# Attention probabilities computed with keys on partitions, a row of minima as two more rows of the product, and row sums from tiles added on GpSimd

## The chip, the cores and the metric

One Trainium2 chip, 8 cores, one program; each core computes its part of the output alone. The time is device microseconds of the slowest core. The engines are named as in the profile: PE (TensorE; PEld its weight loads), DVE (VectorE), ACT (ScalarE), POOL (GpSimd), SP (SyncE, which issues most DMAs). SBUF is the on-chip memory of 128 partitions; PSUM has eight banks of 128 x 512 fp32 that PE writes.

## The reference, cut to what matters

After a bidirectional scan and a layer norm (not touched by the change), four layers of causal attention and a mixture of experts (MoE). SEQ is 1024, the width 128, 16 heads of 64 on 4 groups of keys and values, 8 experts of which two count.

```python
for l in range(4):
    h = _rms(x, ln1_w[l])
    q, k, v = h @ wq[l], h @ wk[l], h @ wv[l]          # heads of 64; rope on q and k
    scores = einsum('bhqd,bhkd->bhqk', q, k) / sqrt(64) + causal_bias
    attn = softmax(scores, axis=-1)
    x = clip(x + einsum('bhqk,bhkd->bhqd', attn, v) @ wo[l], -100, 100)
    h = _rms(x, ln2_w[l])
    for e in range(8):                                 # comb: weights of the best two experts
        out += comb[..., e:e+1] * ((silu(h @ wg[e]) * (h @ wu[e])) @ wd[e])
    x = clip(x + out, -100, 100)
```

## The kernel before, in words

The program is a table of slots (SLOTS). A slot holds at most one piece of main work and some side work, and every engine runs `for k in range(NS)` over the table, with its own part of slot k in a fixed order. Semaphores order the engines among each other; on one engine nothing overtakes.

Main work of a full layer is 128 *units* and then 32 *gu* slots (gate and up products of the MoE, one half of an expert for 512 tokens). A unit is one head and one tile of 128 queries. Four units with the same keys and queries' tile make a *quad*: a full layer has 32, of which 16 have 1 to 4 key tiles (nk), in slots 0 to 63 (the short half), and 16 have 5 to 8, in slots 64 to 127 (the long half). The last layer computes a part of the tokens only: eight quads with nk 4 or 8. Together there are 416 units, 104 quads and 480 pairs of quad and key tile, 144 in each full layer.

For a unit PE computes scores with queries on partitions: two float32r products into ps_s, q by k_hi (L1877) and q by k_lo (L1878), since k is held as a high and a low part. Scores carry the opposite sign. DVE adds the mask and takes the minimum of a row (L1469). ACT computes exp(minimum - score) with the row's sum as a by-product (L1070). Probabilities now have queries on partitions, and the product with values wants keys there: PE transposes them tile by tile (L1894, 1920 in all) into ps_t, ACT copies these to prob_t (L1047). For a quad, PE computes the product with the values (L1917), DVE takes reciprocals of the sums and widens them (L1479, L1482), PE transposes them (L1904), ACT copies them (L1056), and DVE multiplies (L1493). The stages of a unit lie apart by slots:

```python
LAG_RECIP, LAG_T, LAG_SPREAD, LAG_PV, LAG_O, LAG_DOWN = 1, 3, 3, 5, 6, 2
```

Side work stands in slots by a table of numbers (POSITIONS): the products for q and k with rope on DVE (L651, L655, L1441, L1456 and others), v, the output product wo (L1844), norm, its transposes (tr) and the router (rt). For the MoE, PE computes gate and up as three float32r products each (L1786 to L1788), ACT the silu (L1084), DVE the product of both (L1506), PE the down product (L1952), ACT scales it by the router's weight (L1098), and POOL adds it to x (L864). ACT and DVE split each expert's weights into a high and a low part ahead of it (L1124, L1580). SP issues the rope's swaps of halves as DMAs of 64 KB (L736).

## Time and profile before

| | us |
|---|---|
| median of two timed runs | 1360.15 (1360.03 to 1360.27) |
| profiled execution | 1367.49 |
| its span, slowest core (core 6) | 1365.8, mean granted TensorE clock 0.957 |
| median of cores 0 to 3, of cores 4 to 7 | 1356.2 at 0.975, 1363.5 at 0.959 |

| engine | busy us | share of the span | instructions |
|---|---|---|---|
| PE | 1244.5 | 91% | 8163 |
| DVE | 955.5 | 70% | 2345 |
| ACT | 984.2 | 72% | 2453 |
| POOL | 123.8 | 9% | 136 |

The share of busy time is a mean over stages that differ. On the slowest core layer 0 begins its first unit at 137.1 us, its long half at 236.1 and its MoE at 408.2; layer 1 follows at 499.0, 593.7 and 766.4, layer 2 at 857.1, 951.9 and 1125.6, the last layer from 1233.4 to the end. The chain of work that ended last runs over PE for 58% of the span, DVE 17%, time without a visible wait 15%, ACT 7%.

### The profile page before, as it was taken

The numbers are of one execution on the slowest core, as the hardware profiler recorded it, in microseconds if no ns is written. First come the engines' busy times: TensorE is split into PE (matmuls) and PEld (weight loads), VectorE is DVE, ScalarE is ACT, GpSimd is POOL, SyncE is SP. The second block draws the span as 40 slices with busy tenths as digits, with TensorE's granted clock in tenths as the row PEclk, the third lists the DMA queues.
The fourth block names the chain that finished last, engine by engine and source line by source line (L and its number), as shares of the span: only waits on it lengthen the run. The fifth ranks groups of instructions, "written<-read, shape, count | busy, mean of one in ns | idle before, by whom it ended". The sixth has DMA issues, their size and how long they took to land.

```text
span 1365.8 us, 25404 instructions; the slowest of 8 cores (1354.2 to 1365.8 us)
## 1 busy us (share of the span) xinstructions
PE 1244.5 (91%) x8163; PEld 988.4 (72%) x8163; DVE 955.5 (70%) x2345; ACT 984.2 (72%) x2453; POOL 123.8 (9%) x136
## 2 busy tenths in 40 slices
PE   8895999999999988989999999899999999988987
PEld 4763777777778866677777788667777778876766
DVE  6676888876644698897675367898876644557844
ACT  4643888878775778888787567888878874657854
POOL 2341000000002220000000032100000001220001
PEclk9785789999999999999999999999999999989997
DMA  4002121101001231110010013221101001121101
GB/s 128 2 1 90 46 56 45 31 20 30 13 18 43 64 99 43 48 46 18 19 29 10 29 55 88 64 56 45 27 20 24 24 13 44 49 75 39 44 12 28
DMA packets 36225, 55.85 MB, mean 41 GB/s; under 512 B 7808, under 2 KB 17024, under 8 KB 35584
## 3 DMA queue, kind: packets, MB, share of 16 engines
q1 hardware_dynamic: 36096, 54.23, 14.7%
q8 instruction: 69, 1.13, 0.3%
q14 instruction: 60, 0.49, 0.1%
HBM read 32.05 MB, written 0.13 MB: 24 GB/s over the span
## 4 chain that ended last, share of the span: by engine, by line
PE 58%; DVE 17%; issue 15%; ACT 7%; DMA 1%; SPq 1%; POOL 1%; ACTq 0%; DVEq 0%; POOLq 0%
PE ps_o L1917 13%; PE ps_t L1894 10%; PE ps_s L1877 7%; PE ps_s L1878 5%; PE ps_t L1952 4%; PE ps_s L1786 3%; ACT arena L1070 3%; PE ps_s L1788 3%; PE ps_s L1787 3%; DVE ps_s L1469 3%; PE ps_o L1844 2%; DVE qs L1456 2%; DVE arena L1189 2%; DVE arena L655 1%; DVE arena L1441 1%
## 5 line engine op out<-in xcount | busy, mean ns | idle before, releaser
L1469 DVE CUSTOM_DVE_ANT_0 ps_s<-ps_s,masks 128x1024 f32<-128x1024 f32 (+7 forms) x416 | 320.6, 783 | 93.0 <-PE ps_s L1878 91.9
L1047 ACT ACTIVATE arena<-ps_t 128x512 f32<-128x512 f32 (+3 forms) x624 | 294.4, 516 | 108.0 <-PE ps_t L1894 107.2
L1070 ACT ACTIVATE arena<-ps_s,negmax 128x1024 f32<-128x1024 f32 (+7 forms) x416 | 321.8, 774 | 39.0 <-DVE negmax L1469 36.2
L1894 PE MATMUL ps_t<-ident,arena 128*128 128x128 f32 x1920 | 284.4, 277 | 8.0 <-ACT arena L1047 3.6
L1877 PE MATMUL ps_s<-k_hi,qs 128*128 128x512 f32 (+2 forms) x624 | 243.8, 394 | 24.8 <-ACT arena L1070 20.4
L1894 PEld LDWEIGHTS ps_t<-ident,arena 128*128 128x128 f32 x1920 | 223.8, 142 | 52.2 <-issue 30.0
L1917 PE MATMUL ps_o<-arena 128*64 128x256 f32 x1920 | 232.1, 387 | 5.5 <-issue 5.2
L1878 PE MATMUL ps_s<-k_lo,qs 128*128 128x512 f32 (+2 forms) x624 | 215.0, 354 | 0.0
L1917 PEld LDWEIGHTS ps_o<-arena 128*64 128x64 f32 x1920 | 132.3, 137 | 77.9 <-issue 23.0
L1877 PEld LDWEIGHTS ps_s<-k_hi,qs 128*128 128x128 f32 x624 | 119.9, 192 | 71.0 <-issue 49.9
L1506 DVE TENSOR_TENSOR arena<-arena,ps_s 128x512 f32<-128x512 f32 (+1 forms) x112 | 72.4, 647 | 97.1 <-ACT arena L1084 92.9
L1878 PEld LDWEIGHTS ps_s<-k_lo,qs 128*128 128x128 f32 x624 | 120.2, 193 | 12.5
L864 POOL TENSOR_TENSOR x<-x,arena 128x512 f32<-128x512 f32 x48 | 62.8, 1308 | 644.6 <-ACT arena L1098 644.6
L1084 ACT ACTIVATE arena<-ps_s 128x512 f32<-128x512 f32 (+1 forms) x112 | 63.3, 570 | 61.8 <-PE ps_s L1788 61.5
L1786 PE MATMUL ps_s<-h_hi,wg_hi 128*128 128x512 f32 (+1 forms) x224 | 92.1, 411 | 16.0 <-DVE wg_lo L1580 9.0
L1952 PEld LDWEIGHTS ps_t<-arena 128*128 128x128 f32 x832 | 101.1, 192 | 5.1 <-DVE arena L1506 1.2
L1952 PE MATMUL ps_t<-arena 128*128 128x128 f32 x832 | 102.6, 276 | 0.2
L1493 DVE TENSOR_TENSOR arena<-ps_o,r_out 128x256 f32<-128x256 f32 x104 | 44.0, 423 | 75.2 <-PE ps_o L1917 58.4
L1098 ACT ACTIVATE arena<-ps_t,comb 128x128 f32<-128x128 f32 x208 | 59.7, 368 | 48.1 <-PE ps_t L1952 48.1
L1070 ACT ACTIVATION_READ_ACCUMULATOR arena<-ps_s,negmax 128x1 f32 x416 | 93.1, 224 | 0.0
L1788 PE MATMUL ps_s<-h_hi,wg_lo 128*128 128x512 f32 (+1 forms) x224 | 86.4, 386 | 0.0
L1787 PE MATMUL ps_s<-h_lo,wg_hi 128*128 128x512 f32 (+1 forms) x224 | 86.3, 385 | 0.0
(216 smaller groups left out, 1770.8 us busy)
## 6 DMA issues: line engine op xcount, KB each, us to landing
arena<-arena SPq DMA_DIRECT2D x328, 64.0 KB, 2.0
arena<-w_gate_up SPq DMA_DIRECT2D x56, 256.0 KB, 2.6
wqkv<-w_attn SPq DMA_DIRECT2D x28, 192.0 KB, 2.4
arena<-w_down SPq DMA_DIRECT2D x4, 1024.0 KB, 5.9
wo<-w_o SPq DMA_DIRECT2D x28, 128.0 KB, 2.1
wlay<-w_layer SPq DMA_DIRECT2D x4, 133.0 KB, 4.6
hT<-u_feat SPq DMA_DIRECT2D x2, 256.0 KB, 4.4
x<-u_tok SPq DMA_DIRECT2D x1, 512.0 KB, 6.4
```

Source lines behind the costliest of these rows:

```text
L1047: act.activation(prob_t[:, quad, p, hh, k0:k1, :], ps_t[:, ch % 2, 0:(k1 - k0) * P].rearrange("p (k n) -> p k n", n=P), ACT.Copy).then_inc ...
L1070: act.activation(prob[:, n % R_PROB, 0:w], scores_of(n, 0, w), ACT.Exp, scale=-1.0, bias=negmax[:, n % R_ROW:n % R_ROW + 1], accum_out=row ...
L1469: dve.tensor_tensor_reduce(out=scores_of(n, 0, w), in0=scores_of(n, 0, w), in1=mask, scale=1.0, scalar=3e38, op0=ALU.add, op1=ALU.min, acc ...
L1506: dve.tensor_tensor(a_t[:, yi % 2, fh, 0:n], sg[:, m % 2, 0:n], bank(m % 2 * 2 + 1)[:, 0:n], ALU.mult)\
L1786: pe.matmul(dst, w_hi, hi, start=True, stop=False)
L1787: pe.matmul(dst, w_hi, lo, start=False, stop=False)
L1788: return pe.matmul(dst, w_lo, hi, start=False, stop=True)
L1877: pe.matmul(dst, q, k_hi[:, g, k0 * P:k0 * P + w], start=True, stop=False)
L1878: ins = pe.matmul(dst, q, k_lo[:, g, k0 * P:k0 * P + w], start=False, stop=True)
L1894: ins = pe.transpose(ps_t[:, ch % 2, k % CT * P:(k % CT + 1) * P], prob[:, n % R_PROB, k * P:(k + 1) * P], ident[:, :])
L1917: ins = pe.matmul(head_rows(j)[hh * HD:(hh + 1) * HD], v_all[:, kt, g * HD:(g + 1) * HD], prob_t[:, j % 2, :, hh, kt, :], start=(kt == 0), ...
L1952: ins = pe.matmul(bank(4 + yi % 2)[:, t * P:(t + 1) * P], a_t[:, yi % 2, fh, t * P:(t + 1) * P], wd[:, e, fh * P:(fh + 1) * P], start=(fh ...
```

## The change

Scores are computed twice. With queries on partitions there is now only q by k_hi, for the minimum of each row (a part of at most 512 keys at a time, in three banks). DVE casts the four minima of a quad to a bf16 high and low part (cast_minima), PE moves them into two rows by a product with the identity (minima_row), and ACT copies these to rows 64 and 65 of b_ring (row_out). Rows 0 to 63 of b_ring are the queries, copied by two DMAs per quad from ACT's queue. For each key tile of a quad (a *step*) PE then computes scores with keys on partitions for all four heads at once: k_hi by the queries, and k_lo, with two rows of -1 below it, by b_ring, which subtracts the minima. A masked tile (the diagonal one; four per quad in the last layer) gets the mask as a third product. The two banks of steps alternate.

```python
dst = bank_of(("st", n)).rearrange("p (h n) -> p h n", n=P)
pe.matmul(dst, k_hi[:, g, keys], qs[:, query_slot(l, g, c), :, queries], start=True, stop=False)
ins = pe.matmul(dst, k_lo[0:KB, g, keys], b_ring[0:KB, j % R_B, :, :], start=False, stop=tile is None)
if tile is not None:
    ins = pe.matmul(dst, ident_b[:, :], mask_t[:, tile, :].unsqueeze(1).to_broadcast([P, REP, P]),
                    start=False, stop=True)
```

ACT takes the exponential of each step, 128x512, into a ring of eight tiles, and PE multiplies them with the values as they are. POOL adds the tiles of a quad (add_tile, 376 adds in all), PE multiplies the total by ones (row_sums), and ACT turns the sums into reciprocals by Ln and Exp. 1920 transposes with their 624 copies, 624 products by k_lo, and the reciprocal, copy, transposes and copy of each quad are gone. Table loads of ACT are placed by hand (activate). The slots of wo, norm, tr and rt are worked out from the end of a quad: norm, tr and rt of a full layer's short half stand in slots 77, 79 and 83 (before 74, 76, 81), of its long half in 139, 141 and 144 (136, 139, 141). The MoE's banks change: gates use banks 0 to 3, down products 3 and 4 are shared with steps and rows.

The new functions of POOL and ACT, then the order within a slot on ACT and on PE:

```diff
+def add_tile(n):
+    j, kt = STEPS[n]
+    pool.wait_ge(s_e, n + 1)
+    if kt == 1 and j >= R_ACC:
+        pool.wait_ge(s_sum, j - R_ACC + 1)
+    if kt > 1:
+        pool.wait_ge(s_acc, adds_until(n) - 1)
+    total = acc[:, j % R_ACC, :]
+    pool.tensor_tensor(total, probabilities(n - 1) if kt == 1 else total, probabilities(n), ALU.add)\
+        .then_inc(s_acc, 1)
...
+def row_out(j):
+    act.wait_ge(s_row, j + 1)
+    if j >= R_B:
+        act.wait_ge(s_sk, steps_until(j - R_B))
+    activate(b_ring[HD:KB, j % R_B, :, :], bank_of(("row", j))[HD:KB, :].rearrange(
+        "p (h n) -> p h n", n=P), ACT.Copy).then_inc(s_rowo, 1)
...
+def exponentials(n):
+    act.wait_ge(s_sk, n + 1)
+    if n >= R_P:
+        act.wait_ge(s_pv, n - R_P + 1)
+        act.wait_ge(s_acc, adds_until(min(n - R_P + 1, n - 1)))
+    activate(probabilities(n), bank_of(("st", n)), ACT.Exp, scale=-1.0).then_inc(s_e, 1)
...
+def reciprocals(j):
+    act.wait_ge(s_sum, j + 1)
...
+    activate(out_, outputs_of(j, 1), ACT.Ln)\
+        .then_inc(s_ln, 1)
+    act.wait_ge(s_ln, j + 1)
+    activate(out_, out_, ACT.Exp, scale=-1.0).then_inc(s_rw, 1)
...
 for k in range(NS):
...
     if main_at(k, "gu"):
         gate(GU[main_at(k, "gu")])
-    u = main_at(k - LAG_T, "unit")
-    if u:
-        transposed_out(UNIT[u])
+    for j in standing(B_SLOT, k):
...
+        for h in range(2):
+            act.dma_start(b_ring[0:HD, j % R_B, h::2, :].bitcast(F32),
+                         qs[h * HD:(h + 1) * HD, b, h::2, cols].bitcast(F32))\
+                .then_inc(s_b[j % R_B], 16)
+    for n in standing(STEP_SLOT, k):
+        exponentials(n)
+    for j in standing(SUM_SLOT, k):
+        reciprocals(j)
...
+    for j in standing(ROW_SLOT, k):
+        row_out(j)
...
 for k in range(NS):
     if main_at(k, "gu"):
         gate_up(GU[main_at(k, "gu")])
+    for n in scored_at(k):
+        scores(n)
+    for n in standing(STEP_SLOT, k):
+        transposed_scores(n)
+    for j in standing(SUM_SLOT, k):
+        row_sums(j)
+    for n in standing(PV_SLOT, k):
+        times_values(n)
+    for j in standing(ROW_SLOT, k):
+        minima_row(j)
```

The order of PE in the long half, before: two units of a quad with eight key tiles (ps_s scores, ps_t transposes of the unit three slots earlier; "x6" is six in a row).

```order
L1877 MATMUL ps_s<-k_hi,qs 128x512
L1878 MATMUL ps_s<-k_lo,qs 128x512
L1877 MATMUL ps_s<-k_hi,qs 128x512
L1878 MATMUL ps_s<-k_lo,qs 128x512
L1894 MATMUL ps_t<-ident,arena 128x128 x6
L1904 MATMUL ps_o<-ident,r_wide 128x128 x2
```

The same engine at such a quad after the change: L2032 are the scores for the minima, L2056 and L2057 the two products of a step (its bank is called ps_t or ps_s), L2059 the mask, L2082 the row sums, L2072 the values, L2041 the minima.

```order
L2082 MATMUL ps_o<-arena,ones_s 64x256 x2
L2072 MATMUL ps_t<-arena 64x256 x4
L2032 MATMUL ps_s<-k_hi,qs 128x512 x2
L2056 MATMUL ps_t<-qs,k_hi 128x512
L2057 MATMUL ps_t<-b_ring,k_lo 128x512
L2059 MATMUL ps_t<-mask_t,ident_b 128x512
L2072 MATMUL ps_t<-arena 64x256 x2
L2041 MATMUL ps_s<-ident_b,negb 66x128 x4
L2032 MATMUL ps_s<-k_hi,qs 128x512 x2
L2056 MATMUL ps_t<-qs,k_hi 128x512
```

Between two units' scores now stand one or two steps and the values of earlier steps, spread over the slots, where before a unit's transposes stood and, once a quad, all its values.

The order of ACT at the start of a layer's MoE, before: L1084 are gates, L1047 copies of the last transposed tiles, and there is one table load.

```order
L1070 ACTIVATE arena,rowsum<-ps_s,negmax 128x640
L1084 ACT_TABLE_LOAD
L1084 ACTIVATE arena<-ps_s 128x512
L1047 ACTIVATE arena<-ps_t 128x512
L1047 ACTIVATE arena<-ps_t 128x128
L1084 ACTIVATE arena<-ps_s 128x512
L1047 ACTIVATE arena<-ps_t 128x512
```

After the change (every activation has the line L1034 of activate; behind the first load of a pair stands a gate, behind the second an exponential, and r_out is Ln or Exp of row sums):

```order
L1032 ACT_TABLE_LOAD
L1034 ACTIVATE arena<-ps_s 128x512
L1032 ACT_TABLE_LOAD
L1034 ACTIVATE arena<-ps_t 128x512
L1034 ACTIVATE arena<-ps_s 128x512
L1034 ACTIVATE r_out<-ps_o 128x256
L1034 ACTIVATE r_out<-r_out 128x256
L1032 ACT_TABLE_LOAD
L1034 ACTIVATE arena<-ps_s 128x512
L1032 ACT_TABLE_LOAD
L1034 ACTIVATE arena<-ps_t 128x512
```

The exponentials and reciprocals of the last quads stand between the gates, with a table load at each change. The whole program has 60 table loads, before 17.

The order of POOL over layer 0's attention, before: roots of norms (L813), then the MoE's adds (L864).

```order
L848 TENSOR_TENSOR arena<-arena 128x256
L813 TENSOR_TENSOR rstd<-var,neg_half 128x2 x6
L813 TENSOR_TENSOR rstd<-var,neg_half 128x4 x3
L864 TENSOR_TENSOR x<-x,arena 128x512 x3
L813 TENSOR_TENSOR rstd<-var,neg_half 128x4
```

And after (L945 are the roots, L1008 the adds of tiles, L996 the MoE's):

```order
L945 TENSOR_TENSOR rstd<-var,neg_half 128x2 x6
L945 TENSOR_TENSOR rstd<-var,neg_half 128x4 x2
L1008 TENSOR_TENSOR arena<-arena 128x512 x34
L945 TENSOR_TENSOR rstd<-var,neg_half 128x4
L1008 TENSOR_TENSOR arena<-arena 128x512 x75
L996 TENSOR_TENSOR x<-x,arena 128x512
L1008 TENSOR_TENSOR arena<-arena 128x512 x2
```

The root of the norm behind the short half now stands behind 34 adds, and 75 more follow it.

## Rows read from the trace of the kernel before

All are of core 6, the slowest.

**Rows 1.** Windows: stretch, us, busy time (instructions) of PE, PEld, DVE, ACT, POOL, then clock.

```profile
137.10:236.10 99.00, 91.89 (x575) 71.59 (x574) 85.09 (x254) 82.98 (x249) 1.38 (x1) 0.87 0.19 49
499.00:593.70 94.70, 83.39 (x576) 64.64 (x575) 82.23 (x246) 82.45 (x251) 3.57 (x3) 1.00 0.19 53
593.70:766.40 172.70, 165.00 (x1182) 129.63 (x1180) 119.59 (x269) 136.95 (x308) 1.01 (x1) 1.00 0.09 23
766.40:857.10 90.70, 87.08 (x545) 74.39 (x543) 57.02 (x122) 56.74 (x135) 20.58 (x16) 1.00 0.23 64
```

**Rows 2.** Waits of layer 1's long half: total us, times, longest.

```profile
ACT arena L1047 <- PE ps_t L1894: 30.1, 16, 2.8
DVE ps_s L1469 <- PE ps_s L1878: 25.6, 44, 1.1
PEld ps_s L1877 <- issue: 13.7, 30, 1.3
```

**Rows 3.** Timeline of PE in layer 0's long half: start, us, instructions in a row.

```profile
332.12 0.40 PE L1877 MATMUL ps_s<-k_hi,qs 128*128 128x512 f32 x1
332.36 0.39 PE L1878 MATMUL ps_s<-k_lo,qs 128*128 128x512 f32 x1
...
332.94 1.04 PE L1894 MATMUL ps_t<-ident,arena 128*128 128x128 f32 x8
333.90 2.81 PE L1917 MATMUL ps_o<-arena 128*64 128x256 f32 x24
```

**Rows 4.** Timeline of ACT at the start of layer 1's MoE.

```profile
764.58 1.28 ACT L1084 ACT_TABLE_LOAD   x1
766.38 0.60 ACT L1084 ACTIVATE arena<-ps_s 128x512 f32<-128x512 f32 x1 [0.51 <-PE ps_s L1788]
...
771.26 0.60 ACT L1084 ACTIVATE arena<-ps_s 128x512 f32<-128x512 f32 x1 [3.62 <-PE ps_s L1788]
```

**Rows 5.** The page's groups: count, busy us, mean ns, idle time before and its end.

```profile
L1047 ACT ACTIVATE arena<-ps_t 128x512 f32<-128x512 f32 (+3 forms) x624 | 294.4, 516 | 108.0 <-PE ps_t L1894 107.2
L1070 ACT ACTIVATE arena<-ps_s,negmax 128x1024 f32<-128x1024 f32 (+7 forms) x416 | 321.8, 774 | 39.0 <-DVE negmax L1469 36.2
L864 POOL TENSOR_TENSOR x<-x,arena 128x512 f32<-128x512 f32 x48 | 62.8, 1308 | 644.6 <-ACT arena L1098 644.6
```

**Rows 6.** Groups of DVE in layer 1's long half.

```profile
L1469 DVE CUSTOM_DVE_ANT_0 ps_s<-ps_s,masks 128x768 f32<-128x768 f32 (+3 forms) x64 | 66.0, 1031 | 25.9 <-PE ps_s L1878 25.6 <-DVE pe_ L1519 0.2
L1469 DVE DVE_READ_ACCUMULATOR2_ANT negmax<- 128x1 f32 x64 | 9.0, 141 | 0.0
L1456 DVE TENSOR_TENSOR qs<-arena,qs 64x512 fp32r<-64x512 f32 x12 | 8.2, 687 | 0.3
...
L651 DVE TENSOR_TENSOR arena<-arena,cos_t 128x512 f32<-128x512 f32 x8 | 5.5, 687 | 0.0
```

**Rows 7.** Timeline of POOL in layer 0's MoE.

```profile
480.72 1.30 POOL L864 TENSOR_TENSOR x<-x,arena 128x512 f32<-128x512 f32 x1 [4.66 <-ACT arena L1098]
```

**Rows 8.** Timeline of DVE at the same time.

```profile
481.03 1.54 DVE L651 TENSOR_TENSOR arena<-arena,cos_t 128x512 f32<-128x512 f32 x1
```

**Rows 9.** A group of ACT in layer 1's long half.

```profile
L1056 ACT ACTIVATE r_out<-ps_o 128x256 f32<-128x256 f32 x16 | 6.5, 406 | 0.0
```

**Rows 10.** Timeline of SP's queue: four DMA issues in a row.

```profile
680.64 2.42 SPq L736 DMA_DIRECT2D arena<-arena  x4
```

**Rows 11.** A group of DVE in layer 1's short half.

```profile
L1456 DVE TENSOR_TENSOR qs<-arena,qs 64x512 fp32r<-64x512 f32 x16 | 12.1, 755 | 1.0 <-ACT qs L1035 0.7
```

**Rows 12.** Timeline of ACT in layer 1's MoE, from its ninth gate.

```profile
792.02 0.60 ACT L1084 ACTIVATE arena<-ps_s 128x512 f32<-128x512 f32 x1 [1.52 <-PE ps_s L1788]
...
795.20 1.14 ACT L1098 ACTIVATE arena<-ps_t,comb 128x128 f32<-128x128 f32 x4 [1.19 <-PE ps_t L1952]
796.22 0.65 ACT L1124 ACTIVATE wg_hi<-arena 128x512 fp32r<-128x512 f32 x1
```

**Rows 13.** Timeline of ACT as layer 1's first exponential follows layer 0's MoE.

```profile
498.78 1.27 ACT L1035 ACTIVATE qs<-arena 64x512 fp32r<-64x512 f32 x2
500.07 1.28 ACT L1070 ACT_TABLE_LOAD   x1
501.36 0.47 ACT L1070 ACTIVATE arena<-ps_s,negmax 128x256 f32<-128x256 f32 x1
```

More of the change, by code:

```diff
@@ L1 @@
+import itertools
+from collections import namedtuple
 from contextlib import ExitStack
@@ L176, in make_schedule, with after @@
                     lags[ev] = lag
-    return slots, lags, first
-SLOTS, LAGS, FIRST = make_schedule()
+    steps = place_steps([at for at, _, _ in quads], [nk for _, nk, _ in quads])
+    def after(k, ev):
+        while slots[k]["side"] is not None:
+            k += 1
+        stand(k, "side", ev)
+        return k
+    for l in range(LAYERS):
+        for c in range(1 if l == LAST else NCH):
+            outputs = {}
+            for (_, _, block), at in zip(quads, steps.sum):
+                if block[0] == l and block[2] == c:
+                    outputs[block] = at
+            for l_, g, c_ in outputs:
+                k = after(outputs[l_, g, c_] + WO_AFTER, ("wo", l_, g, c_))
+            stand(k + 1, "norm", (l, 1, c))
+            k = after(k + 3, ("tr", l, 1, c))
+            after(k + 3, ("rt", l, c))
+    return slots, lags, first, steps
+SLOTS, LAGS, FIRST, STEPS_PLACED = make_schedule()
 NS = len(SLOTS)
@@ L204, with steps_until, adds_until, standing @@
 UNITS, GUS, ITEMS = list(UNIT), list(GU), list(ITEM)
+NQ = len(UNITS) // 4
+QUAD_SLOT = [UNIT_SLOT[4 * j] for j in range(NQ)]
+NK = [UNITS[4 * j][6] for j in range(NQ)]
+STEPS = STEPS_PLACED.steps
+STEP = {step: n for n, step in enumerate(STEPS)}
+B_SLOT, ROW_SLOT, STEP_SLOT, PV_SLOT, SUM_SLOT = STEPS_PLACED[1:]
+def steps_until(j):
+    return STEP[j, NK[j] - 1] + 1
+def adds_until(n):
+    return sum(kt > 0 for _, kt in STEPS[:n + 1])
+def standing(slots, k):
+    return [n for n, at in enumerate(slots) if at == k]
@@ L939, in _ @@
                 act.wait_ge(s_z, i + 1)
[L940 removed]
+                activate(gates[:, 2 * i:2 * i + 2, :], bank(i).rearrange("p (t d) -> p t d", t=2), ACT.Silu)\
                     .then_inc(s_zs, 1)
@@ L1106, in router_exp @@
                 act.wait_ge(s_rv, ROUTER[ev] * N_RV + 1)
-                act.activation(pe_[:, tiles, :], pe_[:, tiles, :], ACT.Exp).then_inc(s_re, 1)
+                activate(pe_[:, tiles, :], pe_[:, tiles, :], ACT.Exp).then_inc(s_re, 1)
             def qk_high(i):
@@ L1854, in fill_side, with free @@
                 ins.then_inc(s_side, 1)
+            def free(use):
+                for kind, n in BANKS[use][1]:
+                    pe.wait_ge({"min": s_m, "st": s_e, "out": s_oe, "row": s_rowo, "down": s_yw, "half": s_a}[kind], n + 1)
             def scores(n):
```

476 lines of the change are left out of this document (250 added, 226 removed), and 18 rows, old and new, of tables (POSITIONS, POSITIONS_LAST).

## The prediction

> **What bounds the kernel now.** I cut the span of the slowest core into stages first, at the first instruction of each half of an attention block and at the first gate of each mixture-of-experts (MoE) stage. A full layer is 94.7 us of short quads (one to four key tiles), 172.7 us of long quads (five to eight) and 90.7 us of MoE [rows 1]. In the long half PE is busy 165.0 of 172.7 us, ACT 137, DVE 120: PE sets the pace, and ACT's and DVE's long waits there are waits for PE [rows 2]. The short half is another case. Layer 0 runs it at a granted clock of 0.87 and takes 99.0 us, layer 1 at 1.00 takes 94.7, so a clock 13% lower costs 4.5%; PE, DVE and ACT are all busy for 82 to 83 us [rows 1]. There no single engine is the bound, and DVE and ACT lie as near to it as PE. POOL is idle in all of attention (1.0 of 172.7 us) [rows 1].
>
> **PE.** Start to start a float32r matmul 128x512 takes 0.24 us, a transpose 1.04/8 = 0.13, a record of the values product 2.81/24 = 0.117, so one key tile of a quad (four records) 0.47 [rows 3]. A quad of eight key tiles costs before: 16 score matmuls 3.8, 32 transposes 4.2, values 3.7, two spreads 0.3, together 12.0 us. After: 8 score matmuls for the minima 1.9, 8 steps of two matmuls 3.8, one mask matmul 0.24, values 3.7, row sums four records 0.47, four minima matmuls 66x128 at 0.07 to 0.13, 0.4: 10.6 us. So -1.4; with five key tiles (the second score part is two tiles wide) I get 8.1 and 7.3, -0.8. The mean is -1.1 us, times 16 quads -18 us for a long half. A quad of one key tile costs 0.3 more than before (mask, sums, row), one of four 0.3 less: nothing over a short half.
>
> **What takes some of that back in the long half.** After the minima row of a quad, PE has one unit's scores (0.5 us) before the first step, which waits for ACT to copy the row: 0.60 us for 512 columns [rows 4], and up to one exponential of 0.60 before it. That is 0.2 to 0.7 us, 16 times; I take 0.35, +6 us. The second loss is between POOL and DVE. An add 128x512 takes 1.31 us [rows 5]; there are 88 in a long half (104 steps less 16), 115 us of about 160. The trace has a case of what they meet: an add from 480.72 to 482.02, and L651, 0.69 us elsewhere [rows 6], begun at 481.03, took 1.54 [rows 7, 8]; it ended 0.55 us after the add. DVE has 53 instructions with two SBUF operands in this stretch (the largest lines are [rows 6]) and gets 32 to 48 small ones for the cast of the minima. At a share of 0.7 and half an add (0.65) each waits 0.45 us: 24 + 16 = 40 us. DVE's own work stays near 120: the minimum goes from 75 us [rows 6] to about 80 in two parts, casts +7, reciprocal and copy -8. So DVE stands at 160 of 160, beside a PE at 154. I let 7 us of it reach PE; the bounds are 0 (all in DVE's idle 53 us) and 20. The long half: -18 + 6 + 7 = **-5** us, from -18 to +15.
>
> The Trainium skill ("SBUF — State Buffer", "Who interferes with whom") calls this an exclusive lock, held for a whole instruction, between GpSimd and DVE instructions with two SBUF inputs; the pair of rows 7 and 8 agrees, 0.69 us having become 1.54. By that rule alone, with nothing hidden, the long half would be at the +15 end.
>
> ACT is relieved there, from 137 to about 110 us: 104 exponentials of 0.60 [rows 4] in place of the exponentials with their sums and the copies of transposed tiles (774 and 516 ns, 416 and 624 times in all [rows 5]), then two activations of 0.41 [rows 9] and a row copy of 0.60 per quad, and two DMA issues, bounded by nothing and the 0.6 us that SP's swap of 64 KB takes (four in 2.42 us [rows 10]). ACT was not the bound there, so this gives nothing by itself.
>
> **The short half.** PE gains nothing. ACT falls from 82 to some 65 us. DVE (82 of 95 us) gains casts and loses the reciprocals, equal at 7 us, and now meets 24 adds of its own half and a few of the neighbouring one, 33 us of POOL work, a share of 0.35: some 60 instructions with two SBUF operands (the largest line is [rows 11]) and 32 casts wait 0.23 us each, +21 us on an engine with 12 us of idle time. I take **+8**: bounds are 0, if ACT's relief makes up for it, and +20, if DVE is the chain. The root of the norm in slot 77 also stands behind 34 adds in POOL's order; its own 1 us is what DVE waited for before, and a late quad adds one or two adds, 1 to 3 us, to who waits for it (norm, transposes, router): within the 8.
>
> **The head of the MoE.** The last exponentials of a layer now stand among the gates, and each change between exponential and gate is a table load of 1.28 us [rows 4]. I count in ACT's order, from the first such load to the ninth gate: 15 loads 19.2, nine gates 5.4, eight exponentials 4.8, three Ln/Exp pairs 2.4, one row 0.6, four weight copies at 0.65, 2.6, three groups of four scalings at 1.14, 3.4 (both [rows 12]): 38.4 us. Before, the first two gates are 4.88 us apart [rows 4], the ninth gate began 25.6 us after the first [rows 4, 12], and nine slots took some 28. PE needs for the nine slots 9 x 6 x 0.23 = 12.4, steps 4, values 4, sums 1.4, down projections 24 x 0.12 = 3: 25 us, under ACT's 38. The gates hold the banks of the next gate matmuls, so PE waits. **+10** us per layer, from +3 (if the loads fall where ACT waits anyway) to +19 (each on the path).
>
> The Trainium skill ("ScalarE: Activation LUTs", "What ACT_TABLE_LOAD costs") adds a drain of 1.38 us to each load, 2.66 us in all. The trace does not agree at 500 us, where the activation before ends at 500.05 and the one behind starts 0.01 us after the load [rows 13]; by the page's estimate the head would cost 21 us more, 30 in all.
>
> **Last layer.** Eight quads with 4 masks each: PE -0.7 for eight tiles, +0.4 for four, about -1 in all; row waits and the port +3; the tail after the last minimum has cast, row, copy, four steps, three adds in series (3.9), sum, Ln/Exp, about 9 us, as before. +4, from -6 to +15. Loads ahead of the first layer: two small ones and no new stall.
>
> **Sum.** (8 - 5 + 10) x 3 + 4 = +43 us. On the profiled span of 1365.8 us that is 1408.8, with the 1.7 us around it 1410.5; the median stands to the profiled execution as 1360.15 to 1367.49, which gives **1403 us**, 3% slower. Less than 2% (27 us) would not be told from no change.
>
> **Rivals.**
> 1. *PE keeps the pace everywhere* (faster). The waits on DVE stay in its idle time and the loads in ACT's; then a long half gains 15, the short one 2, the MoE head loses 2, the last layer gains 3: -(15 + 2 - 2) x 3 - 3 = -48, 1312 us. For it: ACT is relieved in both halves, and DVE itself waits 25.6 us for scores in a long half [rows 2], time in which it could wait for POOL instead. Against: DVE near 100%.
> 2. *Even.* PE's gain comes through in the long half (-15), the short half and the MoE head are as forecast: +3 x 3 + 4 = +13, 1373 us.
> 3. *POOL and DVE take turns.* If the adds and DVE's two-operand instructions are one chain (POOL 115 + DVE 37 + casts in a long half), the short half costs 20, the long one 10, the head 10, the last layer 7: +127, 1486 us. It decides once an add is late enough that the ring of eight probability tiles is full, so that ACT, then the two score banks, then PE wait. An eight-tile quad has 7 adds, 9.2 us, against PE's 10.6, so a stretch of 1.4 us per quad is enough.
> 4. *Loads cost twice.* If ACT drains at each change, which only a gap of 0.51 us behind one load could hide [rows 4], the 15 loads add up to 15 x 0.51 = 8 us by the row: +24 in all, 1427 us. The Trainium skill's figure for it, on the page named above, would give 1464 us.
>
> **How the numbers follow.** Forecast 0.40, rival 1 0.22, rival 2 0.21, rival 3 0.12, rival 4 0.05. Faster by over 2% is rival 1, 0.22; within 2% is rival 2 and the low edge of the forecast, 0.26; slower the rest, 0.52. The range leaves out about the lower half of rival 1 and the upper half of rival 3: 1312 to 1465 us. The likeliest case alone is 1385 to 1425.
>
> **What would show it.** Right: in the trace after, the long halves are a few us shorter at most, with DVE instructions on two SBUF operands near 1.1 us and PE waiting for b_ring's copy; the short halves are longer with DVE near 95%; at each MoE start some 15 table loads stand in the first 40 us, gates waiting behind them, and PE idle for its banks. Wrong: long halves near 155 us, DVE's idle time still above 30 us in them, or the loads in ACT's waits. A share of POOL above 0.9 in the long halves, with ACT waiting for adds, would mean rival 3.

## The result, and the profile after

The changed kernel takes **1615.95 us** (two runs, 1615.93 and 1615.96) against 1360.15. Some executions are in a slower state, in which the cores of one die are granted a lower clock; over the fast ones the ratio is 1.186, 95% interval 1.18 to 1.192, and all times below are of fast ones. The forecast was 1403, its range ended at 1465: the sign was right, the size was not.

The page after (core 4, span 1614.1 us): engines, the chain of work that ended last, and costly groups with count, busy us, mean ns, idle time before and its end.

```profile
PE 1378.1 (85%) x7331; PEld 888.5 (55%) x7331; DVE 1126.8 (70%) x2606; ACT 862.7 (53%) x1727; POOL 631.2 (39%) x516
PE 52%; DVE 27%; issue 10%; ACT 6%; POOL 3%; DMA 1%; ACTq 1%; SPq 1%; DVEq 0%; POOLq 0%
...
L1008 POOL TENSOR_TENSOR arena<-arena 128x512 f32<-128x512 f32 x376 | 506.6, 1348 | 591.9 <-ACT arena L1034 571.7
L2032 PE MATMUL ps_s<-k_hi,qs 128*128 128x512 f32 (+2 forms) x624 | 221.4, 422 | 88.2 <-DVE negmax L1631 65.5
```

832 fewer matmul records, but PE is busy for 134 us *more* than before. DVE's share of the chain went from 17% to 27%, and the scores for the minima (L2032) stood idle for 65.5 us behind DVE. No engine is near 100%.

Windows of layer 1 after, to be read beside [rows 1]: short half, long half, MoE; columns as there.

```profile
575.60:688.00 112.40, 96.96 (x535) 56.89 (x534) 96.40 (x249) 66.64 (x131) 35.38 (x26) 0.94 0.28 64
688.00:887.30 199.30, 179.00 (x950) 102.73 (x948) 155.34 (x346) 94.76 (x180) 110.57 (x82) 0.93 0.13 30
887.30:1002.70 115.40, 99.13 (x563) 79.72 (x561) 56.68 (x123) 80.18 (x154) 30.75 (x24) 0.96 0.18 49
```

The long half went from 172.7 to 199.3 us on these two cores, with PE busier (165.0 to 179.0), DVE busier (119.6 to 155.3) and the granted clock down from 1.00 to 0.93. Taken as a median over the eight cores and a mean over the three layers, the short half costs 17 us more, the long half 29, the MoE 25; the last attention costs 34.5 more.

Waits in the long half after, the counterpart of [rows 2] (total us, times, longest):

```profile
POOL arena L1008 <- ACT arena L1034: 82.1, 45, 15.5
...
PEld ps_s L2032 <- DVE negmax L1631: 22.7, 16, 4.3
PE ps_s L2032 <- DVE negmax L1631: 17.1, 11, 3.9
```

Before, DVE waited for PE; now PE also waits for DVE. POOL is busy for 110.6 of the 199.3 us and waits 82.1 of them for exponentials: it is not a saturated engine.

How one such wait comes about: POOL, DVE and PE (in this order) in the same microseconds of that half.

```profile
746.54 6.25 POOL L1008 TENSOR_TENSOR arena<-arena 128x512 f32<-128x512 f32 x4 [1.35 <-ACT arena L1034]
...
746.55 1.27 DVE L1643 TENSOR_TENSOR negmax<-negmax 128x4 f32<-128x4 f32 x1
747.85 0.17 DVE L1646 CAST negb<-negmax 128x4 bf16<-128x4 f32 x1
748.06 1.20 DVE L1649 TENSOR_TENSOR negb<-negmax,negb 128x4 bf16<-128x4 f32 x1
749.29 2.37 DVE L1615 TENSOR_TENSOR qs<-arena,qs 64x512 fp32r<-64x512 f32 x2
751.69 1.64 DVE L777 TENSOR_TENSOR arena<-arena,cos_t 128x512 f32<-128x512 f32 x1
...
753.80 0.69 DVE L1631 TENSOR_REDUCE negmax<-ps_s 128x1 f32<-128x512 f32 x1
...
750.49 0.50 PE L2032 MATMUL ps_s<-k_hi,qs 128*128 128x512 f32 x1
754.55 0.58 PE L2032 MATMUL ps_s<-k_hi,qs 128*128 128x256 f32 x1 [3.56 <-DVE negmax L1631]
754.93 0.63 PE L2056 MATMUL ps_t<-qs,k_hi 128*128 128x512 f32 x1
755.36 0.63 PE L2057 MATMUL ps_t<-b_ring,k_lo 66*128 66x512 f32 x1
```

Four adds run back to back. Into them fall two instructions of DVE on 512 numbers each (L1643 joins the minima of a unit's two parts, L1649 takes the low half of the minima), two subtractions for the low part of the queries (L1615) and a rope product (L777), and only then does DVE come to the next minimum. There are three banks for minima and a long unit needs two, so PE has no bank for its next part and stops for 3.56 us. Behind the stop a matmul starts every 0.43 us instead of 0.235: the granted clock is 0.50 from 755 to 760 us, the lower of its two levels.

### The profile page after: what moved, and what is told of

It is laid out like the page before. It is cut to its first block, busy times and chain, and to the rows that moved or that the text cites. A ratio compares the mean times of both kernels' runs of the same rounds, so it can differ in the third digit from the quotient of the medians.

```text
span 1614.1 us, 23954 instructions; the slowest of 8 cores (1598.5 to 1614.1 us)
## 1 busy us (share of the span) xinstructions
PE 1378.1 (85%) x7331; PEld 888.5 (55%) x7331; DVE 1126.8 (70%) x2606; ACT 862.7 (53%) x1727; POOL 631.2 (39%) x516
## 4 chain that ended last, share of the span: by engine, by line
PE 52%; DVE 27%; issue 10%; ACT 6%; POOL 3%; DMA 1%; ACTq 1%; SPq 1%; DVEq 0%; POOLq 0%
PE ps_s L2032 6%; PE ps_t L2072 6%; PE ps_o L2072 5%; DVE ps_s L1633 4%; DVE qs L1615 3%; PE ps_t L2056 3%; PE ps_o L2003 3%; PE ps_t L2108 3%; DVE negmax L1631 3%; PE ps_s L2056 3%; ACT arena L1034 3%; PE ps_t L2057 2%; PE ps_s L1945 2%; PE ps_s L2057 2%; DVE arena L781 2%
## 5 line engine op out<-in xcount | busy, mean ns | idle before, releaser
L1008 POOL TENSOR_TENSOR arena<-arena 128x512 f32<-128x512 f32 x376 | 506.6, 1348 | 591.9 <-ACT arena L1034 571.7
L1034 ACT ACTIVATE arena<-ps_s 128x512 f32<-128x512 f32 (+2 forms) x360 | 211.0, 588 | 185.7 <-PE ps_s L2057 91.6
L2032 PE MATMUL ps_s<-k_hi,qs 128*128 128x512 f32 (+2 forms) x624 | 221.4, 422 | 88.2 <-DVE negmax L1631 65.5
L1034 ACT ACTIVATE arena<-ps_t 128x512 f32<-128x512 f32 (+1 forms) x247 | 147.1, 596 | 178.3 <-PE ps_t L2057 110.1
L1633 DVE CUSTOM_DVE_ANT_0 ps_s<-ps_s,masks 128x512 f32<-128x512 f32 (+3 forms) x416 | 208.0, 509 | 23.2 <-PE ps_s L2032 22.2
L2032 PEld LDWEIGHTS ps_s<-k_hi,qs 128*128 128x128 f32 x624 | 111.4, 201 | 164.0 <-DVE negmax L1631 83.0
L1631 DVE TENSOR_REDUCE negmax<-ps_s 128x1 f32<-128x512 f32 x208 | 142.2, 684 | 73.8 <-PE ps_s L2032 73.2
L996 POOL TENSOR_TENSOR x<-x,arena 128x512 f32<-128x512 f32 x48 | 62.9, 1311 | 221.4 <-ACT arena L1034 221.4
L2072 PE MATMUL ps_t<-arena 128*64 128x256 f32 x948 | 147.1, 418 | 0.0
L2072 PE MATMUL ps_o<-arena 128*64 128x256 f32 x972 | 144.9, 400 | 0.0
L2056 PE MATMUL ps_t<-qs,k_hi 128*128 128x512 f32 x246 | 111.2, 452 | 15.2 <-issue 11.4
L2056 PE MATMUL ps_s<-qs,k_hi 128*128 128x512 f32 x234 | 106.3, 454 | 11.1 <-ACT b_ring L1034 7.0
L1615 DVE TENSOR_TENSOR qs<-arena,qs 64x512 fp32r<-64x512 f32 (+2 forms) x120 | 109.8, 915 | 3.4 <-ACT qs L1034 0.8
L2057 PE MATMUL ps_t<-b_ring,k_lo 66*128 66x512 f32 x246 | 103.1, 419 | 0.0
L2057 PE MATMUL ps_s<-b_ring,k_lo 66*128 66x512 f32 x234 | 98.7, 422 | 0.0
L1034 ACT ACTIVATE arena<-ps_o 128x512 f32<-128x512 f32 (+3 forms) x105 | 61.1, 582 | 65.8 <-PE ps_o L1947 41.0
L2072 PEld LDWEIGHTS ps_t<-arena 128*64 128x64 f32 x948 | 60.7, 145 | 59.8 <-issue 39.1
L1034 ACT ACTIVATE qs<-arena 64x512 fp32r<-64x512 f32 (+3 forms) x128 | 70.3, 559 | 42.7 <-DVE arena L1599 38.4
L2072 PEld LDWEIGHTS ps_o<-arena 128*64 128x64 f32 x972 | 59.6, 139 | 57.2 <-issue 37.3
```

The lines of the kernel that those rows point to most:

```text
L1008: pool.tensor_tensor(total, probabilities(n - 1) if kt == 1 else total, probabilities(n), ALU.add)\
L1034: return act.activation(out_, in_, function, **rest)
L1615: ins = dve.tensor_tensor(qs[other, b, 2 * p + h, dst], src[own], qs[own, b, 2 * p + h, dst].bitcast(F32), ALU.subtract)
L1631: dve.tensor_reduce(dst, src, AX.X, ALU.min).then_inc(s_m, 1)
L1633: dve.tensor_tensor_reduce(out=src, in0=src, in1=masks[:, SEQ - w:SEQ], scale=1.0, scalar=3e38, op0=ALU.add, op1=ALU.min, accum_out=dst).t ...
L2032: pe.matmul(bank_of(use)[:, 0:w], q, k_hi[:, g, k0 * P:k0 * P + w], start=True, stop=True)\
```

## The experiments

The question at first was whether the loss lies between POOL and DVE (the forecast's third rival, in a form of its own), in ACT's table loads, or in PE's own sequence. The table gives the us of the profiled execution as medians over the eight cores; halves and MoE are means over layers 0 to 2 (the MoE of layer 2 includes the start of the last layer). "All" is the span. Conclusions are drawn from these. The kernel before, run again beside them, came to medians of 1356 to 1357 us, so two or three us in the last column say nothing. Of each edit the main lines are shown.

| kernel | short | long | MoE | last attention | all |
|---|---|---|---|---|---|
| before | 96.4 | 171.7 | 96.2 | 100.4 | 1358.9 |
| after | 113.4 | 200.4 | 121.4 | 134.9 | 1606.4 |
| e1_no_adds | 107.8 | 177.0 | 121.1 | 126.2 | 1512.5 |
| e2_no_switch | 114.1 | 201.4 | 109.1 | 135.4 | 1573.0 |
| e3_no_adds_no_switch | 107.3 | 177.1 | 108.8 | 126.0 | 1471.9 |
| e4_before_adds | 104.8 | 180.6 | 96.2 | 101.3 | 1412.3 |
| e5_pairs | 110.2 | 174.1 | 107.6 | 126.2 | 1469.7 |
| e6_memsets | 108.2 | 181.2 | 121.2 | 132.6 | 1531.4 |
| e7_pairs_alone | 112.3 | 200.3 | 120.1 | 136.7 | 1599.7 |
| e8_no_sums | 107.2 | 171.0 | 106.6 | 121.9 | 1445.7 |
| e9_adds_no_sums | 112.8 | 195.7 | 121.6 | 131.4 | 1592.0 |
| e10_lags | 110.5 | 179.1 | 109.1 | 126.3 | 1488.5 |
| e11_lags_alone | 119.9 | 206.0 | 121.9 | 135.4 | 1642.4 |
| e12_cut | 105.7 | 177.0 | 108.5 | 127.8 | 1468.5 |
| e13_row_dmas_on_pool | 107.4 | 177.3 | 109.1 | 126.1 | 1479.3 |

**Adds, table loads, and both.** e1 leaves the adds out (the sums are taken of the identity), e2 takes Copy for Silu in the gates so that no table changes between gates and exponentials, e3 does both.

```diff
# e1
-                for n in standing(STEP_SLOT, k):
-                    if STEPS[n][1]:
-                        add_tile(n)
# e2
-                activate(sg[:, m % 2, 0:n], bank_of(("half", m))[:, 0:n], ACT.Silu).then_inc(s_sg, 1)
+                activate(sg[:, m % 2, 0:n], bank_of(("half", m))[:, 0:n], ACT.Copy).then_inc(s_sg, 1)
```

> The changed kernel with the 376 adds of GpSimd left out (the row sums are taken from the identity in place of the total, so the output is not the reference's; every matmul, exponential and DVE instruction stays). Theory A: the adds block DVE instructions with two SBUF operands, DVE then holds the three banks of the minima, PE idles and its clock falls; a long half should fall from 199 to about 175 us, a short one from 112 to about 98, the last layer by 15, the kernel to about 1465 us. Theory B: PE's own sequence (steps, sums, masks, more changes between kinds of matmul) and the extra DVE instructions are what is longer, and the adds lie beside it: 1595 us or more.

> The changed kernel with a copy in place of the silu in the gates (so the MoE's output is not the reference's), which needs no table: the loads between gates and exponentials go, all else stays. If the loads make the head of the MoE, 15 x 1.28 = 19 us of ACT per layer go and the MoE stage falls from 115 to about 100 us, the kernel by 45 to 60 us to about 1560. If the MoE is longer because the last steps, sums and the output product stand later, it stays within 10 us of 1616.

> Both at once: no adds on GpSimd and copies for the silus (two parts left out). If the two costs are separate the time is that of the changed kernel less both differences, about 1410 us; what then still stands above 1360 is PE's longer sequence and DVE's own additions. If they overlap, it is 20 us or more above that sum.

Measured: 1520.03, 1579.98 and 1478.52 us. Without the adds 94 us go: 23 of each long half, 6 of each short one, 9 of the last attention, nothing of the MoE. Without the loads 33 go, 12 of each MoE and nothing else. (e2 leaves 5 of the 60 loads. The trace before has 19, not 17, so e2 takes out 14 more than the change put in.) Both together give 134, so the two are separate costs that add up. And **113 us over the kernel before are left with neither**: 11 per short half, 5 per long half, 13 per MoE, 26 in the last attention.

How PE spent the span, in us, as medians over the cores: idle time, what the clock took (busy time by the share of the clock that was not granted, an estimate from the records), and the rest, PE's own work at full clock.

| kernel | idle | taken by the clock | PE's own work |
|---|---|---|---|
| before | 124 | 32 | 1203 |
| e3_no_adds_no_switch | 150 | 62 | 1261 |
| e1_no_adds | 177 | 72 | 1261 |
| after | 232 | 112 | 1263 |

So the adds cost 54 us of idle PE and 40 of clock, and next to no work of PE (after less e1). Of the 113 us that are left, 58 are PE's own work, 30 the clock and 25 idle time.

What the adds do to DVE: its groups in layer 1's long half, after, and the same groups without the adds.

```profile
L1615 DVE TENSOR_TENSOR qs<-arena,qs 64x512 fp32r<-64x512 f32 x12 | 13.9, 1157 | 0.3
L1643 DVE TENSOR_TENSOR negmax<-negmax 128x4 f32<-128x4 f32 x16 | 9.6, 600 | 0.5
L1649 DVE TENSOR_TENSOR negb<-negmax,negb 128x4 bf16<-128x4 f32 x16 | 8.9, 554 | 0.6
L777 DVE TENSOR_TENSOR arena<-arena,cos_t 128x512 f32<-128x512 f32 x8 | 7.5, 938 | 0.2
...
L1646 DVE CAST negb<-negmax 128x4 bf16<-128x4 f32 x15 | 4.7, 311 | 0.5
```

```profile
L1611 DVE TENSOR_TENSOR qs<-arena,qs 64x512 fp32r<-64x512 f32 x12 | 8.2, 686 | 0.3
L777 DVE TENSOR_TENSOR arena<-arena,cos_t 128x512 f32<-128x512 f32 x8 | 5.5, 690 | 0.2
L1645 DVE TENSOR_TENSOR negb<-negmax,negb 128x4 bf16<-128x4 f32 x16 | 2.7, 166 | 0.5
L1639 DVE TENSOR_TENSOR negmax<-negmax 128x4 f32<-128x4 f32 x15 | 2.4, 163 | 0.5
```

Each instruction with two SBUF operands takes 0.25 to 0.47 us longer; the forecast had 0.45. But the stage lost 23 us, not 7. Of these, 14 are idle PE and 9 the clock. In the rows of e3 (core 1) PE's own waits for the minima are 5.0 us of the long half, where after the change they were 17.1:

```profile
PE ps_s L2028 <- DVE negmax L1627: 5.0, 5, 1.3
```

**The adds in the kernel before.** e4 adds 672 adds of 128x256 to POOL there (0.81 us each, 541 us in all, 506.6 after the change), on arrays that nobody waits for before the last layer.

```diff
+                        pool.tensor_tensor(x_own[:, :, :].rearrange("p t d -> p (t d)"), cos_t[:, 0:OWN], sin_t[:, 0:OWN], ALU.add).then_inc(s_extra, 1)
```

> The kernel before with GpSimd work added and nothing else: for each quad of the three full layers twice (key tiles - 1) adds 128x256 of the two rope tables, 672 in all, each waiting for the exponentials of a unit, with a result that nobody reads until it is overwritten. Theory A by the lock alone: some 100 DVE instructions per layer wait 0.25 to 0.45 us, the short halves grow by 8 to 15 us, the long ones, with 53 us of idle DVE time and four banks, by 0 to 10: 1385 to 1430 us. If GpSimd's work beside DVE costs nothing, 1360 to 1367.

Measured: 1417.33. The cost is 53 us over the cores, 8 per short half and 9 per long half, 0 in the MoE. In a long half 176 such adds, 142 us of POOL, cost this kernel 9 us, where 81 of 1.35 us, 110 us, cost the changed one 23. Each of these adds is shorter and so holds DVE for less at a time; whether that or the order of the kernel before makes the difference was not isolated.

**Does POOL block by being busy, or by reading?** e6 puts a memset of 128x1536 (1.38 us) in the place of each add: POOL is as busy and in the same order, but reads nothing.

```diff
-                total = acc[:, j % R_ACC, :]
-                pool.tensor_tensor(total, probabilities(n - 1) if kt == 1 else total, probabilities(n), ALU.add)\
-                    .then_inc(s_acc, 1)
+                pool.memset(acc[:, :, :], 1.0).then_inc(s_acc, 1)
```

> The changed kernel with each add on GpSimd replaced by one memset 128x1536 of some 1.4 us that waits for and signals the same, reads nothing, and whose result nobody reads (row sums from the identity, so the output is not the reference's). If what costs is the exclusion between DVE instructions with two SBUF operands and GpSimd instructions that read SBUF, it is as without adds: 1505 to 1540 us, with DVE's durations normal. If it is the lateness of the sums (reciprocals, outputs, ring of tiles) or any work of GpSimd, it stays at 1590 us or more.

Measured: 1546.82. By the cores' medians 19 of the 94 us of the adds remain, 4 of 23 in a long half. Two groups of DVE over the whole run with memsets, and then without POOL's work (e1):

```profile
L1644 DVE CAST negb<-negmax 128x4 bf16<-128x4 f32 x104 | 66.4, 638 | 3.5
L777 DVE TENSOR_TENSOR arena<-arena,cos_t 128x512 f32<-128x512 f32 x80 | 58.3, 729 | 6.5 <-ACT arena L1032 5.3
```

```profile
L777 DVE TENSOR_TENSOR arena<-arena,cos_t 128x512 f32<-128x512 f32 x80 | 58.5, 731 | 6.5 <-ACT arena L1031 5.3
L1642 DVE CAST negb<-negmax 128x4 bf16<-128x4 f32 x104 | 17.9, 172 | 3.6
```

So most of the adds' price is their reading: the two-operand product is not held up by memsets (729 against 731 ns), while the one-operand cast is, 638 against 172 ns. Under the adds it was the products that suffered (690 to 938 ns) and the cast less (311). The Trainium skill ("SBUF — State Buffer", "Who interferes with whom") says just this: two-input DVE instructions contend with a GpSimd instruction that reads SBUF and not with one that only writes it, while copies and casts can take the shared pair of ports when their operands allow it. Both rows agree. In the full layers the run also shows that the order of POOL's work and the waits for it (ACT's for the ring of tiles, rival 3) are not what costs: they are the same here. The last attention is another case: there 6 of the adds' 9 us stay with memsets, so most of that price is not the reading; what it is was not followed up.

**PE's sequence of kinds.** Without adds and loads PE is busy for 361 us of layer 1, before for 335 [rows 1], where the forecast had 18 less in the long half and nothing elsewhere. The windows of e3 (core 1): short half, long half, MoE.

```profile
524.30:631.60 107.30, 97.17 (x535) 57.15 (x534) 83.17 (x249) 65.41 (x130) 3.56 (x3) 0.94 0.28 67
631.60:809.00 177.40, 168.58 (x949) 98.89 (x947) 123.24 (x346) 93.97 (x180) 1.01 (x1) 0.98 0.15 34
809.00:911.90 102.90, 95.61 (x562) 77.58 (x561) 55.60 (x123) 57.45 (x137) 20.71 (x16) 0.98 0.20 53
```

Start to start, at full clock and without idle time, what the change took out of this layer came to 112 us (transposes 66, products by k_lo 37.5, spreads 8) and what it put in to 109 (steps 77, row sums 16, masks 9, minima 7). But two groups that it left in place got dearer: the scores for the minima went from 43.0 to 50.7 us, the values from 67.1 to 76.6. The rows show a step's four value records followed by scores, then by another step (PE of the kernel after, long half, at full clock):

```profile
720.38 0.39 PE L2056 MATMUL ps_s<-qs,k_hi 128*128 128x512 f32 x1
720.61 0.39 PE L2057 MATMUL ps_s<-b_ring,k_lo 66*128 66x512 f32 x1
720.93 0.65 PE L2072 MATMUL ps_t<-arena 128*64 128x256 f32 x4
721.51 0.74 PE L2032 MATMUL ps_s<-k_hi,qs 128*128 128x512 f32 x2
```

From L2057 to L2072 it is 0.32 us, not 0.23; the four value records take 0.58 start to start, not the 0.47 of [rows 3] where 24 stand in a row. A step that stands alone, as here, costs 0.2 us more than was priced. In layer 1's long half the values stand in 57 groups, mostly of one or two steps; before there were 16. e5 puts the values into every second slot (e3 otherwise), which leaves 30 groups; e7 does that in the changed kernel.

```diff
-        value=in_order(score[n] + LAG_PV[long[j]] for n, (j, _) in enumerate(steps)),
+        value=in_order((score[n] + LAG_PV[long[j]]) // 2 * 2 for n, (j, _) in enumerate(steps)),
```

> The kernel of the third experiment (no adds on GpSimd, copies in place of silus: two parts left out) with the products with the values moved into every second slot, so that two groups of 8 records stand as one of 16. Theory C: what is left above the kernel before, some 120 us, is PE's own sequence, longer by the changes between float32r and fp32 matmuls (the last record of a values group takes 0.31 us, not 0.12, the matmul behind it 0.34, not 0.24, the step ahead of it 0.32): a merged pair spares about 0.3 us, 32 in a long half, some 20 in a short one, so -10 and -6 us per layer, and 1425 to 1450 us. Theory D: the rest is waiting along the chain from minima to steps, which the values' place doesn't touch: 1470 us or more.

> The changed kernel, complete, with the values in every second slot. Where PE waits for the banks of the minima, a shorter sequence of PE gives nothing, so the gain should be less than in the experiment without adds: the last third of a long half and the MoE head alone, -3 to -6 us per layer, 1595 to 1610 us. If PE's sequence were the bound throughout, it would be 1570 us or less.

Measured: 1482.66 and 1605.36; by the cores' medians 2 and 7 us less. (Cores 4 to 7 of e5 had a granted clock of 0.930; on cores 0 to 3, at 0.948 against 0.946 in e3, it is 8 less.) The long half of e3 gets 3 us shorter and the short half 3 longer. With 27 groups fewer that is 0.11 us a group, by which the 41 groups more than before come to 5 us of a long half, an estimate. So the break between kinds has a price that the rows and this run both show, but it is not the whole of what PE's sequence costs more. The rest is read from the rows; no run took it apart.

**The row sums on PE.** e8 is e3 without the products with ones, e9 the changed kernel without them (in both, the first of ACT's two activations for the reciprocal is then a copy of the identity).

```diff
-                for j in standing(SUM_SLOT, k):
-                    row_sums(j)
```

> The kernel of the third experiment (no adds, copies for the silus) with PE's products for the row sums left out as well (208 in the program, 16.5 us of PE per full layer in that kernel's trace; ACT makes its two activations from a constant). If what is left above the kernel before is PE's own sequence, about all of this comes off the time: -10 to -17 us per layer, -35 to -50 in all, 1430 to 1445 us. If it is waiting along the chain from minima to steps, less than 15 us come off.

> The changed kernel, with its adds and its silus, without PE's products for the row sums (what GpSimd adds is not read; the output is not the reference's). It takes the same work from PE as the run beside it. If in the changed kernel DVE, held up by the adds, sets the pace of the short halves and of the first half of a long one, less comes off than there: 10 to 30 us, 1585 to 1605 us. If PE sets the pace here too, the same 35 to 50 us come off.

Measured: 1452.08 and 1597.8. By the medians 26 and 14 us less, or 32 and 20 from the first scores on: the part ahead of them, which the edit leaves alone, was some 6 us longer in both. The long half gains 6 of the 7.5 us that its 64 records take at 0.117 us, and is then 171.0, as before the change: without adds, **the long half is bound by PE's sequence**. The short half gains nothing against e3 (0.1 us): PE's own work falls by 6 us there, but 3 of idle time and 3 of clock come instead, so PE's sequence is not its only bound. With the adds, 5 us of a long half come through.

**Distances in slots.** e10 (e3) and e11 (changed kernel) put the row of minima and the steps of quads with one to three key tiles one slot later, so that the chain minimum, cast, row, copy has more time; one item of the last layer's q and k moves from slot 28 to 29 with it.

```diff
-LAG_B, LAG_ROWS, LAG_ST, LAG_DOWN = 2, (5, 5), (7, 6), 2
+LAG_B, LAG_ROWS, LAG_ST, LAG_DOWN = 2, (6, 5), (8, 6), 2
```

> The kernel of the third experiment (no adds, copies for the silus) with the row of minima and the steps of the quads of one to three key tiles one slot later (6 and 8 slots behind the quad in place of 5 and 7); one projection of the last layer stands a slot later to make room. If what is left in the short halves (107 us against 96 before, and no shorter without the row sums) is PE waiting for the row of minima and its copy, PE's waits for them go and a short half falls to 97 to 103 us, the kernel to about 1450 us. If it is DVE's and PE's work or the clock, it stays at 105 to 109 us and the kernel within 10 us of 1478.

> The changed kernel, complete, with the same lags. If the waits for the row of minima hold PE in the short halves there too, these fall from 113 to about 105 us and the kernel to about 1590 us; if the adds on GpSimd hold DVE up there, the later place gives at most 3 us per layer, 1605 to 1618 us.

Measured: 1495.56 and 1657.81; by the cores' medians 17 and 36 us *more*. The short halves got 3 and 7 us longer. That the distances are too short falls.

**What holds the short half and the last attention?** e12 is e3 with the product for the row reading the identity, so that it needn't wait for DVE's cast (the rows subtracted aren't the minima). e13 is e3 with the two DMAs per quad for b_ring issued by POOL.

```diff
# e12
-                pe.wait_ge(s_bl, j + 1)
...
-                    ins = pe.matmul(dst[0:KB, h * P:(h + 1) * P], negb[:, j % R_B, 2 * h:2 * h + KB], ident_b[:, :], start=True, stop=True)
+                    ins = pe.matmul(dst[0:KB, h * P:(h + 1) * P], ident_b[:, 0:KB], ident_b[:, :], start=True, stop=True)
# e13, taken from ACT's program into POOL's
+                    for h in range(2):
+                        pool.dma_start(b_ring[0:HD, j % R_B, h::2, :].bitcast(F32),
+                                     qs[h * HD:(h + 1) * HD, b, h::2, cols].bitcast(F32))\
+                            .then_inc(s_b[j % R_B], 16)
```

> The kernel without the adds and without the extra table loads (gates by Copy in place of Silu), in which the product that moves the minima to two rows reads the identity and does not wait for DVE's cast: the rows subtracted are not the minima, everything else is computed and ordered as there. It takes DVE's last step (cast) out of the chain minimum, cast, row, copy, step. Compared with the kernel without adds and loads, by medians over the cores: short half 107 us per layer, long half 177, last attention 126, all 1472. Theory A, the short half and the last attention are held by that chain through DVE: the short half falls to 98 to 102, the last attention to 105 to 115, the long half by 2 to 5, all together to 1425 to 1445. Rival, the chain's DVE end is hidden behind other waits and PE's own sequence or ACT's queue holds them: short 105 to 108, last attention 122 to 127, all 1460 to 1475.

> The kernel without the adds and without the extra table loads (gates by Copy in place of Silu), in which the two DMAs per quad that copy the queries to the ring of rows are issued from POOL's queue instead of ACT's. POOL has almost nothing to do in attention there. Each issue takes about 0.6 us of ACT's queue, 1.2 us a quad, 19 us in a half of 16 quads. Theory B, these issues hold up exponentials and row copies in the short half, where a quad takes about 6.7 us: the short half falls from 107 to 99 to 103, the long half (177) by 0 to 3. Rival, ACT has idle time enough there: short 105 to 108, all 1465 to 1475; if POOL's issues are slower, a few us more.

Measured: 1473.09 and 1484.31 us; the short half is 105.7 and 107.4 us against 107.3, the last attention 127.8 and 126.1 against 126.0. The cast is worth 1.6 us of a short half at most, ACT's issues nothing, and neither holds the last attention; both ideas fall. (In e13 the last MoE got 5 us longer, which was not followed up.)

What the rows of e3 (core 1) show: the short half of layer 1 from its start to its 17th, 33rd, 49th unit and its end, and the first 86 us of the last attention.

```profile
524.30:554.30 30.00, 23.95 (x109) 15.39 (x108) 22.02 (x66) 14.99 (x32) 3.56 (x3) 0.77 0.30 73
554.30:578.00 23.70, 22.95 (x135) 12.71 (x134) 18.90 (x59) 16.23 (x32) 0.00 (x0) 1.00 0.27 65
578.00:602.70 24.70, 23.43 (x140) 13.82 (x139) 21.39 (x65) 16.40 (x33) 0.00 (x0) 1.00 0.31 73
602.70:631.60 28.90, 26.84 (x156) 15.23 (x155) 20.86 (x61) 17.79 (x35) 0.00 (x0) 1.00 0.24 57
...
1318.60:1345.00 26.40, 21.73 (x70) 11.29 (x70) 15.41 (x41) 9.78 (x22) 0.00 (x0) 0.63 0.16 39
1345.00:1375.00 30.00, 23.34 (x90) 14.28 (x91) 21.40 (x50) 13.18 (x28) 0.00 (x0) 0.80 0.18 45
1375.00:1405.00 30.00, 28.80 (x164) 15.62 (x162) 22.58 (x53) 16.66 (x33) 0.00 (x0) 1.00 0.20 49
```

The same part of the last attention before the change, on core 6:

```profile
1233.00:1260.00 27.00, 22.68 (x132) 17.03 (x132) 21.17 (x53) 21.40 (x53) 0.00 (x0) 0.95 0.16 39
1260.00:1290.00 30.00, 26.74 (x174) 20.91 (x174) 26.83 (x56) 26.34 (x57) 0.00 (x0) 0.94 0.19 46
```

By medians over the cores and the mean of three layers, the quarters are 3.6, 1.7, 1.0 and 4.5 us longer than before. In the first, PE waits for DVE's first minima, and the clock is granted at 0.77; in the last, PE is busy 26.8 of 28.9 us at full clock. Split as above, 8 of a short half's 11 us are PE's own work (83.1 to 91.4 us) and 2 the clock. In the last attention PE is idle for 11.3 of the first 56.4 us, before for 7.6 of 57, but it has 0.63 and then 0.80 of the clock where before it had 0.95 and 0.94. Its third quad's first scores begin 36 us after the stage's start, before 22 us after. The first two quads have nothing beside them there (empty slots follow), so PE does their row, steps and masks in a chain with short waits, in part at the lower level of the clock, where a matmul takes 0.43 instead of 0.235 us. Over the whole last attention the clock takes 12 of the 26 us, PE's own work is 8 and idle time 5, by the same split; no run here tried to change it.

## Why the prediction was wrong, by its own steps

- **PE in the long half, -18: this step failed first.** Each instruction was priced by its duration in an unbroken row of its own kind. At full clock PE's own work in a long half is 165.4 us in e3, before it was 164.2: +1 in place of -18. The work that went was priced too high: a transpose at 0.13 us, where start to start it took 0.113 on the mean, 7 us over the 416 of a long half. The steps that came cost 0.52 us in place of 0.48, 4 us. And the groups that stayed got dearer: in layer 1's long half the scores went from 29.9 to 34.9, the values from 43.9 to 49.5. In the short half and the MoE, where the forecast put nothing for it, it grew by 8.3 and 6.5 us. So a full layer has 16 us more of it, not 18 less: over the span that is the 58 us of the table, where the forecast had -55, the largest part of the miss. With it fell the basis of rivals 1 and 2 too. Signs stood in [rows 3]: the eight transposes last 1.04 us, but the next group starts 0.96 after the first of them, and a matmul of 0.40 us has its successor 0.24 later only where that is of the same kind.
- **The row wait, +6, was right**: 0.37 us per quad, 6 us a long half.
- **POOL and DVE in the long half, +7: the second failure, 23 by e1.** The delay of each DVE instruction was right (0.45 us; 0.25 to 0.47 measured), and so was the lock between two-operand instructions and adds (e6). Wrong was that DVE's idle time of 53 us would take most of it up. DVE still has 44 us of it in the long half after, one of the forecast's own signs of being wrong, but its delays can come in a bunch, as behind the four adds above, and three banks for minima let PE run only one unit ahead. That the banks are the link is read from the waits; no run changed their number. The upper bound, 20, was short as well, and stops of PE came with a lower clock: 0.93 in this half (core 4), 0.98 in e3 (core 1).
- **The short half, +8: measured +17**, still inside its bound of 20. The adds are 6 of them. The other 11 were put at nothing, "PE gains nothing"; 8 of them are PE's own work and 2 the clock.
- **The head of the MoE, +10: measured +25.** The table loads are 12 of them at most (e2), near the forecast. The other 13 stay without loads (e3): steps, values and sums of the last quads were moved behind the first gate, and the forecast hid PE's 25 us under ACT's 38. With ACT relieved they show: 6.5 us are PE's own work (90.0 to 96.5, mean of the layers), 4 idle time and 3 the clock. As to the drain that the Trainium skill ("ScalarE: Activation LUTs", "What ACT_TABLE_LOAD costs") adds to a load, the trace after disagrees again; ACT at the first gates of layer 1:

```profile
888.99 1.28 ACT L1032 ACT_TABLE_LOAD   x1 [1.58 <-PE ps_s L1947]
890.28 0.60 ACT L1034 ACTIVATE arena<-ps_s 128x512 f32<-128x512 f32 x1
890.89 1.28 ACT L1032 ACT_TABLE_LOAD   x1
892.19 0.60 ACT L1034 ACTIVATE arena<-ps_s 128x512 f32<-128x512 f32 x1
```

  0.01 us stand on either side of the second load. Rival 4 falls with it.
- **The last layer, +4: measured +33** (the last attention alone 34.5), beyond its bound of 15. Adds 9; 26 without adds and loads. "PE about -1" was 8 by the split, the clock took 12 more, and the prediction looked at the tail but not at the start, where the longer chain of a quad stands alone.
- **Rival 3** named the right partners and a wrong link. ACT and the ring of tiles are not what passes the delay to PE in a long half: PE waits for DVE's minima there, POOL's share is 0.55, not above 0.9, and no wait of ACT for adds is among the long ones. Its +127 was near the adds' and loads' 134 by luck: its 20 for a short half (adds: 6) and its 10 for a long one (23) missed in opposite directions.

The sum by the runs, over the medians of the cores: adds 94, loads 33, 7 for both at once, and 113 that are PE's own longer work (58), its clock (30) and idle time (25). 94 + 33 + 7 + 113 = 247, 1358.9 to 1606.4.

## What to carry to other kernels

Price a matmul by the row of the kind that will stand *before and behind* it, not by a row of its own kind: the scores and values that the change left in place cost 127 us of a layer in the new order, 110 in the old. When an engine off the path (here POOL) slows one that feeds PE, ask how many banks PE can run ahead, not how idle the slowed engine is on the mean: a stop of 3 us passes 50 us of idle time by, and is paid again in the clock (14 and 9 us of a long half here). A change that makes the chain of one item longer is to be priced where an item stands alone, at the start and the end of a stage.
